# Graph attention: two equal halves of 257 columns, eight slots for scaled groups, four low halves ahead of the first mask

**Trace summary.** How to read it: one execution, slowest core, us unless ns; L and a number is a source line. 1 busy time by engine, 2 the same in 40 slices (tenths; PEclk the granted TensorE clock), 3 DMA queues, 4 the chain that set the end, 5 groups by cost and what they waited for, 6 DMA issues and landing times.

```text
span 1105.3 us, 25903 instructions
## 1 busy us (share of the span) xinstructions
PE 1046.4 (95%) x9067; PEld 913.3 (83%) x9067; DVE 812.2 (73%) x1411; ACT 229.0 (21%) x536; POOL 720.4 (65%) x687
## 2 busy tenths in 40 slices
PE   7994399999999999999999999999999999799996
PEld 6883278888888888888888888888888888688885
DVE  6968878877777777776666666677776666789772
ACT  5777732222222000000000000000000000000101
POOL 4760546766665777767667666777666678884651
PEclk9995599999999999999999999999999999899998
DMA  8600888888886888888888888888888885324870
GB/s 197 132 0 0 320 288 332 326 318 339 305 317 240 331 334 328 325 339 300 314 311 316 315 319 320 322 319 320 317 309 312 318 301 219 141 72 179 312 278 19
DMA packets 54266, 295.83 MB, mean 268 GB/s; under 512 B 8160, under 2 KB 17248, under 8 KB 21344
## 3 DMA queue, kind: packets, MB, share of 16 engines
q0 software_dynamic: 43488, 285.25, 69.2%
q1 hardware_dynamic: 10752, 10.29, 4.3%
HBM read 286.92 MB, written 8.59 MB: 267 GB/s over the span
## 4 chain that ended last, share of the span: by engine, by line
PE 90%; DVE 5%; issue 2%; DMA 1%; SPq 1%; ACT 0%; POOL 0%; ACTq 0%; DVEq 0%; POOLq 0%
PE acc L1179 85%; PE acc L1118 4%; PE acc L1110 1%; SPq L342 1%; DVE tables L812 1%; DVE work L888 1%; DMA adj_ring<-in_adj,adj_idx 1%; DMA tables<-in_x 1%; DVE work L915 1%; DVE work L802 0%; ACT scaled L563 0%; DVE late L668 0%; DVE tau L803 0%; DVE tables L690 0%; DVE adj_ring L804 0%
## 5 line engine op out<-in xcount | busy, mean ns | idle before, releaser
L1179 PE MATMUL acc<-tables,work 128*128 128x258 f16 (+1 forms) x8576 | 955.7, 273 | 22.2 <-DVE work L915 16.3
L1179 PEld LDWEIGHTS acc<-tables,work 128*128 128x128 fp8e4 x8576 | 838.1, 98 | 139.9 <-issue 23.3
L434 POOL DMA_INDIRECT adj_ring<-in_adj,adj_idx_now x248 | 338.7, 1366 | 166.2 <-issue 83.9
L888 DVE TENSOR_SCALAR work<-adj_ring 128x2048 fp8e4<-128x2048 int32 x244 | 336.6, 1398 | 64.7 <-DMA adj_ring<-in_adj,adj_idx_now 36.5
L915 DVE STREAM_TRANSPOSE work<-work 128x512 uint32<-128x512 uint32 x268 | 186.0, 698 | 94.1 <-PE acc L1179 93.7
L472 POOL DMA_INDIRECT out<-late,out_idx_now x64 | 160.1, 2502 | 124.1 <-DVE late L960 120.2
L612 ACT ACTIVATE late<-late,rden 128x256 f32<-128x256 f32 x64 | 32.5, 509 | 520.6 <-DVE late L948 520.6
L604 ACT ACTIVATE late<-acc 128x258 f32<-128x258 f32 x64 | 24.7, 386 | 306.4 <-PE acc L1179 306.3
L466 POOL DMA_INDIRECT late<-in_x,x_idx_now x64 | 64.8, 1012 | 19.4 <-issue 18.9
L956 DVE SCALAR_TENSOR_TENSOR late<-late 128x256 f32<-128x256 f32 x64 | 27.3, 427 | 65.7 <-ACT late L613 65.7
L1118 PE MATMUL acc<-adj_ring 128*128 128x258 f32 x256 | 66.7, 384 | 2.2 <-DVE adj_ring L705 1.2
(11 more groups left out here) (161 smaller groups left out, 445.6 us busy)
## 6 DMA issues: line engine op xcount, KB each, us to landing
tables<-in_x SPq DMA_DIRECT2D x24, 256.0 KB, 10.5
adj_ring<-in_adj,adj_idx_now POOLq DMA_INDIRECT x248, 7.9
tables<-in_x SPq DMA_DIRECT2D x12, 128.0 KB, 4.0
tau<-tau_tbl SPq DMA_DIRECT2D x4, 256.0 KB, 7.9
late<-in_x,x_idx_now POOLq DMA_INDIRECT x64, 8.6
out<-late,out_idx_now POOLq DMA_INDIRECT x64
tables<-in_x SPq DMA_DIRECT2D x8, 64.0 KB, 2.3
adj_ring<-in_w SPq DMA_DIRECT2D x1, 256.0 KB, 2.7
```

Of the source, the lines that this page charges most:

```text
L434: nc.gpsimd.indirect_dma_start(adj_ring[:, g, :], None, adj_rows, bass.IndirectOffsetOnAxis(ap=rows, axis=0))\
L888: nc.vector.tensor_scalar(dst, src, 0, None, ALU.is_gt, saturate=False).then_inc(s_last, 1)
L1179: last = nc.tensor.matmul(acc[b][where][a][:, 0:(FE, F)[a]], turned[:, slot_, m % PB, :, m // PB], tables[:, c, m, cols], start=(m == 0), ...
```

**Starting point.**

| what | value |
|---|---|
| time, median of 3 runs (lowest to highest) | 1106.66 us (1105.49 to 1108.35) |
| profiled execution: its time, its span | 1107.0 us, 1105.3 us |
| busy: PE, DVE, ACT, POOL | 1046.4, 812.2, 229.0, 720.4 us |
| matmuls of the tiles (L1179) | 955.7 us busy, 8576 of them |
| low half (L812), high half (L569), four scalings (L563) | 1226 ns, 1067 ns, 1.69 us |
| mask (L888), transpose (L915) | 1398 ns, 698 ns |
| first low half, third low half | begun at 99.34 us, 109.77 us |
| loads into `tau` issued at, median time to landing | 133.58 us, 7.9 us |
| granted clock of TensorE, mean | 0.969 |

**Reference program.**

```python
h = jnp.maximum(_layernorm(x, axis=-1), 0.0)          # x: 8192 x 256 f32
h = h @ W1 + b1                                        # W1: 256 x 256
e = jax.nn.leaky_relu((h @ a1)[:, None] + (h @ a2)[None, :] + b2, 0.2)
attention = jnp.where(adj > 0, e, -1e12)               # adj: 8192 x 8192 int32, sparse
attention = jax.nn.softmax(attention, axis=1)
x = x + jax.nn.elu(attention @ h)
```

**Patch.** The low half of each chunk moves from column 257 to column 264 of its 528 columns, and both matmuls of a chunk now have 257 columns: the low half's own sum of weights is accumulated in its own bank, where before the high half's matmul took the low half's weight as its 258th column. VectorE adds both sums with the other columns, and one small operation per tile (L940) falls away. The buffer of the thresholds grows so that it holds two more slots for scaled groups; the order in which groups take slots is a list; the load of the thresholds waits for the last low half of the first table. One low half moves from behind the first tile to the place ahead of its first mask.

```diff
--- before.py
+++ after.py
@@ -69,8 +69,9 @@
     CH = QN // R
     FD = F + 1
     FE = F + 2
-    PITCH = 2 * FD + 14
-    HALF = (slice(0, FD), slice(FD, 2 * FD))
+    ROW = F + 8
+    PITCH = 2 * ROW
+    HALF = (slice(0, FD), slice(ROW, ROW + FD))
     KK = F // P
     PACK = 4
     PB = QN // (R * PACK)
@@ -128,7 +129,9 @@
         gamma_tbl = nc.dram_tensor("gamma_tbl", [N, 1], F32).ap()
         tau_tbl = nc.dram_tensor("tau_tbl", [QUADS, QN], F32).ap()
 
-        tau = sb("tau", [P, QN], F32)
+        tau_room = sb("tau_room", [P, 2 * TB * FD], F32)
+        tau = tau_room[:, 0:QN]
+        beside = tau_room[:, :].rearrange("p (o k f) -> p o k f", o=2, k=TB)
         work = sb("work", [P, 6 * 1024], F32)
         is_lo = work[:, 0:CH * P // 2].bitcast(F16).rearrange("p (k i e) -> p k i e", i=P, e=PAIR)
         is_hi = tau[:, :].bitcast(F16)[:, 0:CH * TILES].rearrange("p (k t e) -> p k t e", t=TILES, e=PAIR)
@@ -225,7 +228,6 @@
         gamma_low = sb("gamma_low", [P, TILES], F32)
         fac_low = sb("fac_low", [P, 2, CH], F32)
         flag = sb("flag", [P, 1], F32)
-        total = sb("total", [P, 1], F32)
         den = sb("den", [P, 1], F32)
         rden = sb("rden", [P, 1], F32)
 
@@ -320,12 +322,16 @@
 
             return 1 if what == ONE_MINUS and b == 1 else 0
 
+        SLOTS = (0, 1, 4, 5, 6, 7, 2, 3, 0, 1, 7, 6, 2, 3, 0, 1)
+
         def slot_of_group(j):
 
-            o = j % (2 + SPARE) if j < 12 else j % 2
-            return scaled[:, o, :, :] if o < 2 else spare[:, o - 2, :, :]
-
-        SLOT_LAST = {j: j - 2 - SPARE for j in range(2 + SPARE, 12)} | {12: 6, 13: 7, 14: 12, 15: 13}
+            o = SLOTS[j]
+            return scaled[:, o, :, :] if o < 2 else beside[:, o - 2, :, :] if o < 4 else spare[:, o - 4, :, :]
+
+        def last_in_slot(o, j):
+
+            return max((i for i in range(j) if SLOTS[i] == o), default=None)
 
         def mixed(T, lists):
 
@@ -362,7 +368,7 @@
             sp.dma_start(tau_tbl.rearrange("g (m r) -> m g r", m=CH),
                          tau_t.rearrange("m (g r) -> m g r", g=QUADS)).then_inc(s_table, 16)
             sp.wait_ge(s_table, 48)
-            sp.wait_ge(s_adj[QUADS - 1], 16)
+            sp.wait_ge(s_low, STEPS + CREDIT["s_low"])
             for q in range(QUADS):
                 sp.dma_start(tau[R * q:R * q + R, :], tau_tbl[q:q + 1, :].broadcast_to((R, QN))).then_inc(s_tau, 16)
 
@@ -575,11 +581,14 @@
                 high(scaled[:, o, :, :], MINUS, v * HG + o * TB)
 
             def x_group(j):
-                if j in SLOT_LAST:
-                    act.wait_ge(s_low, SLOT_LAST[j] + 1 + CREDIT["s_low"])
+                before_it = last_in_slot(SLOTS[j], j)
+                if before_it is not None:
+                    act.wait_ge(s_low, before_it + 1 + CREDIT["s_low"])
+                elif SLOTS[j] in (2, 3):
+                    act.wait_ge(s_hot, SORT)
                 scale(slot_of_group(j), PLUS, j * TB, j + 1)
-                if j >= 12:
-                    act.wait_ge(s_low, j - 3 + CREDIT["s_low"])
+                if j >= STEPS - SPARE:
+                    act.wait_ge(s_low, last_in_slot(j - (STEPS - SPARE) + 4, j) + 1 + CREDIT["s_low"])
                 high(slot_of_group(j), PLUS, j * TB)
 
             act.wait_ge(s_fac, 1)
@@ -601,9 +610,9 @@
             def tile(T, b, what):
                 act.wait_ge(s_mlast, T + (1 + CREDIT["s_mlast"]))
                 act.wait_ge(s_sum, T + (CREDIT["s_sum"] - 1))
-                first = nc.scalar.activation(parts[:, b, 0, :], acc[b][bank_of(b, what)][HIGH][:, 0:FE], ACT.Copy)
+                first = nc.scalar.activation(parts[:, b, 0, 0:FD], acc[b][bank_of(b, what)][HIGH][:, 0:FD], ACT.Copy)
                 if what == MIXED:
-                    nc.scalar.activation(parts[:, b, 1, :], acc[b][1][HIGH][:, 0:FE], ACT.Copy,
+                    nc.scalar.activation(parts[:, b, 1, 0:FD], acc[b][1][HIGH][:, 0:FD], ACT.Copy,
                                          scale=gamma[:, bass.ds(T, 1)]).then_inc(s_copy, 1)
                 else:
                     first.then_inc(s_copy, 1)
@@ -861,7 +870,7 @@
             nc.vector.tensor_scalar(z, z, 0.0, None, ALU.max).then_inc(s_grid, 1)
             dve.wait_ge(s_mean, 1)
             put(nc.vector.tensor_scalar(hmean[:, :], bank[MEAN][:, 0:F], 1.0 / N, None, ALU.mult))
-            for j in range(3, 6):
+            for j in range(3, 7):
                 plus_low(j)
             lists = list_ends(dve)
             plus_end = plus_pairs(dve, 1)
@@ -921,29 +930,26 @@
 
                 dve.wait_ge(s_copy, S + 1)
                 if what == MIXED:
-                    nc.vector.scalar_tensor_tensor(out=parts[:, b, 0, 1:FD], in0=acc[b][0][LOW][:, 0:F], scalar=1.0 / LOW_SCALE,
-                                                   in1=parts[:, b, 0, 1:FD], op0=ALU.mult, op1=ALU.add).then_inc(s_mix, 1)
-                    nc.vector.scalar_tensor_tensor(out=parts[:, b, 1, 1:FD], in0=acc[b][1][LOW][:, 0:F],
-                                                   scalar=gamma_low[:, bass.ds(S, 1)], in1=parts[:, b, 1, 1:FD],
+                    nc.vector.scalar_tensor_tensor(out=parts[:, b, 0, 0:FD], in0=acc[b][0][LOW][:, 0:FD], scalar=1.0 / LOW_SCALE,
+                                                   in1=parts[:, b, 0, 0:FD], op0=ALU.mult, op1=ALU.add).then_inc(s_mix, 1)
+                    nc.vector.scalar_tensor_tensor(out=parts[:, b, 1, 0:FD], in0=acc[b][1][LOW][:, 0:FD],
+                                                   scalar=gamma_low[:, bass.ds(S, 1)], in1=parts[:, b, 1, 0:FD],
                                                    op0=ALU.mult, op1=ALU.add).then_inc(s_mix, 1)
                     dve.wait_ge(s_mix, S * 2 + 2)
                     nc.vector.tensor_tensor(parts[:, b, 0, :], parts[:, b, 0, :], parts[:, b, 1, :], ALU.add).then_inc(s_sum, 1)
                 else:
                     dve.sem_inc(s_mix, 2)
-                    nc.vector.scalar_tensor_tensor(out=parts[:, b, 0, 1:FD], in0=acc[b][bank_of(b, what)][LOW][:, 0:F],
+                    nc.vector.scalar_tensor_tensor(out=parts[:, b, 0, 0:FD], in0=acc[b][bank_of(b, what)][LOW][:, 0:FD],
                                                    scalar=1.0 / LOW_SCALE,
-                                                   in1=parts[:, b, 0, 1:FD], op0=ALU.mult, op1=ALU.add).then_inc(s_sum, 1)
+                                                   in1=parts[:, b, 0, 0:FD], op0=ALU.mult, op1=ALU.add).then_inc(s_sum, 1)
 
             def numerator(S, b):
 
                 dve.wait_ge(s_sum, S + (1 + CREDIT["s_sum"]))
-                nc.vector.scalar_tensor_tensor(out=total[:, :], in0=parts[:, b, 0, FD:FE], scalar=1.0 / LOW_SCALE,
-                                               in1=parts[:, b, 0, 0:1], op0=ALU.mult, op1=ALU.add).then_inc(s_tail, 1)
-                dve.wait_ge(s_tail, S * 4 + 1)
-                nc.vector.tensor_scalar(flag[:, :], total[:, :], 0.0, None, ALU.is_equal).then_inc(s_tail, 1)
-                dve.wait_ge(s_tail, S * 4 + 2)
-                nc.vector.tensor_tensor(den[:, :], total[:, :], flag[:, :], ALU.add).then_inc(s_tail, 1)
-                dve.wait_ge(s_tail, S * 4 + 3)
+                nc.vector.tensor_scalar(flag[:, :], parts[:, b, 0, 0:1], 0.0, None, ALU.is_equal).then_inc(s_tail, 1)
+                dve.wait_ge(s_tail, S * 3 + 1)
+                nc.vector.tensor_tensor(den[:, :], parts[:, b, 0, 0:1], flag[:, :], ALU.add).then_inc(s_tail, 1)
+                dve.wait_ge(s_tail, S * 3 + 2)
                 nc.vector.reciprocal(rden[:, :], den[:, :]).then_inc(s_tail, 1)
                 nc.vector.scalar_tensor_tensor(out=parts[:, b, 0, 1:FD], in0=hmean[:, :], scalar=flag[:, :],
                                                in1=parts[:, b, 0, 1:FD], op0=ALU.mult, op1=ALU.add).then_inc(s_num, 1)
@@ -1055,8 +1061,8 @@
                     make_masks(0, g, ONE_PLUS, PLUS)
                     turn(0, 0, g, ONE_PLUS, PLUS)
                     if g < QUADS - 1:
-                        plus_low(6 + g)
-                for j in range(9, STEPS):
+                        plus_low(7 + g)
+                for j in range(10, STEPS):
                     plus_low(j)
                 dve.wait_ge(s_table, 48)
                 tile_single(1, 1, 0, plus_sum)
@@ -1073,7 +1079,7 @@
                 for b in range(2):
                     minus_low(CH - HG + b * TB, b, STEPS + STEPS - 1 + b)
             with dve.Else():
-                for j in range(6, STEPS):
+                for j in range(7, STEPS):
                     plus_low(j)
                 dve.wait_ge(s_tau, 64)
                 with dve.Fori(0, STEPS // 2) as v:
@@ -1175,9 +1181,8 @@
             def matmuls(b, where, slot_, c, some):
                 for k in some:
                     m, a = k // 2, k % 2
-                    cols = (slice(0, FE), slice(FE, 2 * FD))[a]
-                    last = nc.tensor.matmul(acc[b][where][a][:, 0:(FE, F)[a]], turned[:, slot_, m % PB, :, m // PB],
```

(3 more changed lines are left out.)

**Outcome.** Faster: a run takes 1.1% less time than it did.

| | before | after |
|---|---|---|
| time, median | 1106.08 us | 1094.55 us |
| lowest to highest | 1105.22 to 1108.35 | 1092.96 to 1096.85 |
| ratio, 95% interval | | 0.9894, 0.9875 to 0.9913 |
| span of the profiled execution | 1105.3 us | 1092.5 us |

The change gives 11.5 us, and the two traces differ by 12.8 us. The page of the kernel after, as in the earlier trace rows: busy us, mean ns, idle time before and its releaser.

The account below looks back on a forecast made before the run. The prediction took TensorE's matmuls over the tiles as the bound and summed 2.2 (idle gap) + 1.8 (slow clock) + 0.2 (tail) = 4.2 us gained, giving 1102.6 us, 8 times in 10 between 1098.5 and 1107.5.

Parts of the forecast that it names:

- The gap ahead of tile 1: Before tile 1's matmuls: VectorE begins its masks near 138.5, 3.9 us earlier, so TensorE's idle 2.2 us go.
- each pair of matmuls has 514 columns before and after, so its work there stays the same: TensorE's matmuls over the tiles: 258 + 256 columns become 257 + 257, so no change in their work was forecast.
- The rival "an odd count of columns costs as much as the next even one": TensorE's matmuls: 516 columns per pair, 3.7 us more; with a 3 us gap before tile 2, near 1109 us; no own chance.
- The new gap before tile 2: TensorE waits before tile 2 because the thresholds' load meets that tile's gathers; 3 us in the slower case.
- 1.8 us of slow clock: Tile 1, behind the idle gap: 16.1 us at granted clock 0.50 against 14.3 us; about 1.8 us go.
- The load of the thresholds against the gathers: Near 138.5 the later load meets tile 2's gathers; a gap of a microsecond and a second slow clock stretch are possible.
- The shorter tail: At the kernel's end, the shorter tail gives some 0.2 us.

**Why the prediction was wrong.**

**The main cause.** The kernel took 1094.6 us, 11.5 us less than before, where a gain of 4.2 us and a time of 1102.6 us had been forecast; the time lay below the range of 1098.5 to 1107.5. The largest cause is the place from which TensorE reads the low half of each chunk's table: with it put back alone, 8.2 us of the gain are gone. (A tile of 128 rows is 64 pairs of matmuls, one of each pair with a chunk's high half and one with its low half.) The gain came from three sources, of which only the last had been seen. The new place saves 8.4 us and the odd widths cost 3.6, net 4.8. The addresses behind a buffer that grew by 32 bytes give 3.3. The gap ahead of tile 1, the second tile, in which TensorE waited 2.2 us for VectorE's masks, closed; that gives 3.9, by the difference of two measured ratios. Measured apart, the three add up to 12.0 us. That the kernel would become faster was forecast rightly; the size was not, as two of the three sources were missing.

**The step that failed: "each pair of matmuls has 514 columns before and after, so its work there stays the same".** Counting columns does not price a matmul here: the 8576 matmuls were busy 955.7 us before and 947.6 us after. The change also moved the low half from 516 to 528 bytes behind its row's start. With 257 columns twice, a tile of 64 pairs takes 14.214 us at 516 bytes, 14.240 at 520 and 14.080 at 528; with 258 and 256 columns, 14.152 us at 516 and 14.027 at 528. The place is thus worth 0.134/64 or 0.125/64, about 2.0 ns for each matmul of the low half, 8.4 us over the kernel's 67 tiles' worth of matmuls (0.125 x 67, with the widths of the kernel before). With the low half put back to 516 bytes and nothing else, the changed kernel took 1104.2 us, a ratio of 0.9968 to the kernel before instead of 0.9894: 8.2 us, the largest single effect found. With the low half at 520 bytes the ratio was 0.9993. The diff shows the move; the prediction did not price it.

**The rival "an odd count of columns costs as much as the next even one" came true, and its price too; the time it led to, near 1109 us, did not.** It was priced at 3.7 us. At the same place, 257 + 257 columns take 14.080 us a tile and 258 + 256 take 14.027: 0.053/64 = 0.83 ns a pair, two columns at 2.4 GHz, 3.6 us over 67 tiles. At 516 bytes the difference is 14.214 - 14.152 = 0.062 us a tile, 0.97 ns a pair. No other odd count was run. The cost is in the measured time, hidden under the 8.4 us of the place. Net, the columns save 14.152 - 14.080 = 0.072 us a tile, 4.8 us; made alone they gave 5.4 us (ratio 0.9951). The new gap before tile 2, which the rival also wanted, did not open.

The Trainium skill, page "TensorE: Matmul & The Clock Gate", section "Wait — 56ns, not 53.3ns?", gives N / 2.4 GHz + about 2.5 ns from the start of one matmul to the next at full clock. As an estimate by that rule, a pair of 514 columns takes 219.2 ns; 258 + 256 at 528 bytes measured 14.027/64 = 219.2 ns, so the trace agrees, 257 + 257 at the same place is 0.8 ns over it, and the kernel before, at 221.1 ns, was 1.9 ns over it. The Trainium skill's page "SBUF — State Buffer", section "Specifications (TRN2)", speaks of 16-byte cachelines and of a penalty for each crossing to a new line. The step between 520 and 528 bytes agrees with lines of 16 bytes; but 257 f16 columns touch 33 such lines from any of the three starts, so the count of crossings alone does not explain the 2 ns.

**The step that was missing: a grown buffer moves all that lies behind it.** The prediction took the larger thresholds' buffer for room for slots and nothing else. The kernel before with that buffer grown from 8192 to 8224 bytes a partition, the new bytes unused, and nothing else took 1102.9 us, ratio 0.9970, 3.3 us less. Its masks took 1320 ns instead of 1398 and the mixed tiles' first masks 2510 instead of 2666, so VectorE no longer held TensorE up among the mixed tiles: a gap of 1.06 us went, behind which the clock had stayed at 1.00. That is a third of the 3.3 us. With the buffer alone, the seven tiles' worth with the mixed tiles took 106.1 us in its trace where they had taken 109.0; the other 1.8 us of that difference are the first gap of that stretch (4.98 against 5.94 us) and the slow clock behind it (3.9 against 5.4 us at 0.50), which do not follow the buffer: with slots and order beside the grown buffer they were 5.36 and 5.4 us. So that 3.3 us come from the addresses is shown; by which waits, beyond the 1.06 us, is not. With the columns alone, where the buffer had its old size, the gap among the mixed tiles was 2.80 us, so its own cost is not the same in every kernel. The growth and the slots cannot be told apart in the changed kernel's diff, but with the buffer alone the gap ahead of tile 1 stayed (3.23 us) and the gap among the mixed tiles went.

**The gap ahead of tile 1: right, with luck in one term.** Seven low halves instead of six now stand ahead of the first mask (four in the place that had three), and there are eight slots instead of six. It was forecast that VectorE would begin tile 1's masks near 138.5 and be done near 146.3, that the gap of 2.2 us would go, with 1.8 us of slow clock behind it. VectorE began at 137.73 and was done at 145.28; from the first matmul to tile 1's end the changed kernel took 30.85 us instead of 35.33, 4.5 us against the 4.0 forecast, with the granted clock at 1.00 from 136 on. With slots and order of the low halves but the old columns it was 30.55 us, and with the grown buffer alone 35.05 us, so the slots and the order are its cause. Which of the two does more was not run. The 1.8 us of slow clock are not a fixed price of such a gap: in the kernel with the columns alone the gap was 3.26 us, the clock behind it stayed at 1.00, and tile 1 took 14.4 us instead of 16.1. Nor do slots and order close the gap in every execution: with the low half put back, VectorE waited 2.12 us for the store of the thresholds' table, and TensorE stood still for 1.22 us. Over all runs, slots and order give 0.35% or 3.9 us, the difference of two measured ratios and uncertain by about 0.2%.

**The load of the thresholds against the gathers: right to be called harmless in the likely case.** The load, made to wait for the last low half, was issued at 137.91, near the 138.5 forecast, and did not delay tile 2: VectorE's last turn for it was done at 159.68, and TensorE wanted it at 161.3.

**The shorter tail: right.** One small operation less behind the last tile, 9.1 us against 9.3.

The sum, in the ratios of kernels run alone: columns 0.49%, grown buffer 0.30%, slots and order 0.65% - 0.30% = 0.35%, together 1.14%, 12.6 us; the change measured 1.06% (0.87 to 1.25), so within the intervals nothing is left over.

**What to carry to other kernels.**

Where a stream of matmuls is the bound, price each by the time from one start to the next and look at where its moving operand starts, not only at how many columns it has: here starts at 516 and 520 bytes cost 2 ns of 110 against one at 528, a multiple of 16, and an odd count 0.4 ns. The changed layout with even widths was the fastest of all (1091.9 us), but it left out one feature's low half; a layout that has even widths, the start at 528 bytes and every column was not run. And when an edit changes the size of a buffer, run the size alone: what lies behind it moves, and that can be worth as much as the edit.

**What the runs showed of the hardware.**

- The start of TensorE's moving operand: with 257 f16 columns, 516 and 520 bytes behind a row that starts at a multiple of 32 were slow (14.214 and 14.240 us a tile), 528 fast (14.080). So a multiple of 8 was not enough, and a multiple of 16 was. The mechanism is not shown, nor what other starts cost; and the end of what is read moved with its start.
- An odd count of columns: 257 twice took 220.0 ns a pair and 258 + 256 took 219.2 ns.
- 32 bytes more in front of VectorE's mask buffers: a mask of 128 x 2048 took 1320 ns instead of 1398, GpSimd's stores of the result (rough spans) 2119 ns instead of 2502. What it is about the addresses is open.
- Behind the gap of 2.23 us in the kernel before, the granted clock was 0.50 (1.2 GHz) at 151, and the tile took 16.1 us where a steady one took 14.15. Behind one of 3.23 us, with the buffer grown alone, it took 16.1 us too. Behind a gap of 1.22 us at 146.45, in the changed kernel with the low half at 258, the clock stayed at 1.00 and the tile took 14.5 us (147.67 to 162.15); behind a gap of 3.26 us, with the columns alone, it stayed at 1.00 as well and the tile took 14.4 us (149.55 to 163.92). The length of the gap alone does not tell which it will be.
